# Graph attention on one core: the maxima handed to nodes by products with exchanged operands, two spare products a step, three accumulators

## The diff under test

- The hand-over of maxima to nodes (`hand_over`) has the edges' values as the stationary operand and the one-hot matrix as the moving one, four products accumulated into one [16 H x 128] tile; each edge group has a column block of its own in a zero-filled buffer. ScalarE copies that tile to SBUF (`hand_out`), and one product with the identity turns it back into [128 x 16 H] (`best_of`), which VectorE reduces as before.
- The hand-over is made one step earlier than before, so `end_of` and `onehot_of` on VectorE and `terms_of` on ScalarE move one step earlier; the one-hot ring grows from four to six slots.
- `stream` runs twice a step with one product each, instead of twice with two.
- The sums have three accumulators in PSUM instead of four.
- On VectorE the chain `top_of` goes ahead of `gap_of`.

```diff
@@ constants and buffers
-STREAMED = 4
+    EH, HOT, SUMS = GROUP * 4 * H, 6, 3
-        onehot = sb("onehot", [P, 4, GROUP * P])
+        onehot = sb("onehot", [P, HOT, GROUP * P])
-        ends = sb("ends", [P, 2, GROUP, 4, H])
+        ends = sb("ends", [P, 2, 5 * EH])
+        by_end = sb("by_end", [EH, 2, P])
-        small_ps = [ph.psum(f"small_ps{u}", [P, 512]) for u in range(2)]
+        small_ps, handed_ps = ([ph.psum(f"{x}{u}", [P, 512]) for u in range(2)] for x in ("small_ps", "handed_ps"))
+        sums_ps = [ph.psum(f"sums_ps{u}", [P, 512]) for u in range(SUMS)]
-        sums_ps = [ph.psum(f"sums_ps{u}", [P, 512]) for u in range(4)]
@@ scalar engine
+            def hand_out(j):
+                act.wait_ge(handed, j + 1)
+                if j >= 2:
+                    act.wait_ge(maxed, j - 1)
+                act.copy(by_end[:, j % 2, :], handed_ps[j % 2][0:EH, 0:P]).then_inc(handed_out, 1)
+
-            for j in range(-4, STEPS):
+            for j in range(-5, STEPS):
+                if exists(j + 3):
+                    hand_out(j + 3)
                 if exists(j):
                     weigh(j)
                 if exists(j + 1):
                     factor_of(j + 1)
-                if exists(j + 4):
-                    terms_of(j + 4)
+                if exists(j + 5):
+                    terms_of(j + 5)
                 if exists(j + 3):
                     hot_t_of(j + 3)
@@ tensor engine
-                if j >= 4:
-                    pe.wait_ge(added, j - 3)
+                if j >= SUMS:
+                    pe.wait_ge(added, j - SUMS + 1)
...
-            def best_of(j):
-                pe.wait_ge(onehots, j + 1)
-                pe.wait_ge(ends_made, j + 1)
-                if j >= 2:
-                    pe.wait_ge(bests, j - 1)
-                for k in range(GROUP):
-                    ins = pe.matmul(best_ps[j % 2][:, cols(k, 4 * H)], onehot[:, j % 4, cols(k, P)],
-                                    ends[:, j % 2, k, :, :].rearrange("p q h -> p (q h)"), start=True, stop=True)
-                ins.then_inc(maxed, 1)
-
...
-            for j in range(-3, STEPS):
+            def hand_over(j):
+
+                pe.wait_ge(onehots, j + 1)
+                pe.wait_ge(ends_made, j + 1)
+                if j >= 2:
+                    pe.wait_ge(handed_out, j - 1)
+                for k in range(GROUP):
+                    ins = pe.matmul(handed_ps[j % 2][0:EH, 0:P], ends[:, j % 2, cols(k, EH)],
+                                    onehot[:, j % HOT, cols(k, P)], start=(k == 0), stop=(k == GROUP - 1))
+                ins.then_inc(handed, 1)
+
+            def best_of(j):
+                pe.wait_ge(handed_out, j + 1)
+                if j >= 2:
+                    pe.wait_ge(bests, j - 1)
+                pe.matmul(best_ps[(j + 1) % 2][:, 0:EH], by_end[:, j % 2, :], mem.ident[0:EH, 0:EH], start=True, stop=True
+                          ).then_inc(maxed, 1)
+
+            for j in range(-4, STEPS):
                 if exists(j):
                     sum_of(j)
                 if exists(j + 2):
                     look_up(j + 2)
-                stream(STREAMED // 2)
                 if exists(j + 3):
                     best_of(j + 3)
-                stream(STREAMED // 2)
+                stream(1)
+                if exists(j + 4):
+                    hand_over(j + 4)
+                stream(1)
@@ vector engine
-                chains = [(gap_of, j + 1, 4), (top_of, j + 2, 6), (end_of, j + 3, 4)]
+                chains = [(top_of, j + 2, 6), (gap_of, j + 1, 4), (end_of, j + 4, 4)]
...
-                if exists(j + 3):
-                    onehot_of(j + 3)
+                if exists(j + 4):
+                    onehot_of(j + 4)
```

More of the change, by code:

```diff
@@ L1928, in attend @@
         weighed = sb("weighed", [P, 2, GROUP, H, C + 1])
-        small_ps = [ph.psum(f"small_ps{u}", [P, 512]) for u in range(2)]
+        small_ps, handed_ps = ([ph.psum(f"{x}{u}", [P, 512]) for u in range(2)] for x in ("small_ps", "handed_ps"))
         best_ps, look_ps = ([small_ps[u][:, cols(x, 256)] for u in range(2)] for x in range(2))
+        sums_ps = [ph.psum(f"sums_ps{u}", [P, 512]) for u in range(SUMS)]
         spare_ps = ph.psum("spare_ps", [P, 512])
-        sums_ps = [ph.psum(f"sums_ps{u}", [P, 512]) for u in range(4)]
         landed = [sem(f"landed{r}") for r in range(DEEP)]
         key_loaded = [sem(f"key_loaded{r}") for r in range(DEEP)]
-        (cleared, arrived, freed, term_ins, dists, hots, rels, onehots, turns, scans, backs, ends_made, maxed,
+        (cleared, arrived, freed, term_ins, dists, hots, rels, onehots, turns, scans, backs, ends_made, handed, handed_out, maxed,
          bests, cands, overs, growns, drops, raised, looked, scores, lows, gaps, cuts, factors, weights,
@@ L1938, in attend @@
             sem(x) for x in ("cleared", "arrived", "freed", "term_ins", "dists", "hots", "rels", "onehots", "turns",
-                             "scans", "backs", "ends_made", "maxed", "bests", "cands", "overs", "growns", "drops",
+                             "scans", "backs", "ends_made", "handed", "handed_out", "maxed", "bests", "cands", "overs", "growns", "drops",
                              "raised", "looked", "scores", "lows", "gaps", "cuts", "factors", "weights",
@@ L2051, in sum_of @@
                 pe.wait_ge(act_weighed, j + 1)
-                if j >= 4:
-                    pe.wait_ge(added, j - 3)
+                if j >= SUMS:
+                    pe.wait_ge(added, j - SUMS + 1)
                 for k in range(GROUP):
-                    ins = pe.matmul(sums_ps[j % 4][:, 0:W], onehot[:, j % 4, cols(k, P)],
+                    ins = pe.matmul(sums_ps[j % SUMS][:, 0:W], onehot[:, j % HOT, cols(k, P)],
                                     weighed[:, j % 2, k, :, :].rearrange("p h c -> p (h c)"),
@@ L2127, in top_of @@
                     dve.wait_ge(maxed, j + 1)
-                    dve.tensor_reduce(best[:, u, :], best_ps[u][:, 0:GROUP * 4 * H].rearrange("p (x h) -> p h x", h=H),
+                    dve.tensor_reduce(best[:, u, :], best_ps[1 - u][:, 0:EH].rearrange("p (x h) -> p h x", h=H),
                                       AX.X, ALU.max).then_inc(bests, 1)
@@ L2169, in end_of @@
                     if j >= 2:
-                        dve.wait_ge(maxed, j - 1)
-                    dve.tensor_tensor(ends[:, u, :, :, :],
+                        dve.wait_ge(handed, j - 1)
+                    dve.tensor_tensor(ends[:, u, :].rearrange("p (k c) -> p k c", k=GROUP)[:, :, 0:4 * H]
+                                      .rearrange("p k (q h) -> p k q h", h=H),
                                       back[:, u, 0:GROUP * H].rearrange("p (k h) -> p k h", h=H).unsqueeze(2)
@@ L2184, in onehot_of @@
                 dve.wait_ge(rels, j + 1)
[L2185 to L2188, removed]
+                if j >= HOT:
+                    dve.wait_ge(products, j - HOT + 1)
+                dve.tensor_tensor(onehot[:, j % HOT, :].rearrange("p (k n) -> p k n", n=P),
                                   mem.iota[:, :].unsqueeze(1).broadcast_to([P, GROUP, P]),
@@ L2208, in add @@
                     dve.wait_ge(products, j + 1)
-                    dve.scalar_tensor_tensor(into, into, factor[:, j % 4, :], sums_ps[j % 4][:, 0:W], ALU.mult, ALU.add
+                    dve.scalar_tensor_tensor(into, into, factor[:, j % 4, :], sums_ps[j % SUMS][:, 0:W], ALU.mult, ALU.add
                                              ).then_inc(added, 1)
@@ L2216, in add @@
                     dve.wait_ge(products, j + 1)
-                    dve.tensor_tensor(into, into, sums_ps[j % 4][:, 0:W], ALU.add).then_inc(added, 1)
+                    dve.tensor_tensor(into, into, sums_ps[j % SUMS][:, 0:W], ALU.add).then_inc(added, 1)
             dve.memset(terms[:, :, :], 0.0).then_inc(cleared, 1)
-            for j in range(-4, STEPS + 1):
+            dve.memset(ends[:, :, :], 0.0).then_inc(cleared, 1)
+            dve.wait_ge(cleared, 2)
+            for j in range(-5, STEPS + 1):
                 if exists(j):
                     weigh(j)
-                if exists(j + 4):
-                    rel_of(j + 4)
-                chains = [(gap_of, j + 1, 4), (top_of, j + 2, 6), (end_of, j + 3, 4)]
+                if exists(j + 5):
+                    rel_of(j + 5)
+                chains = [(top_of, j + 2, 6), (gap_of, j + 1, 4), (end_of, j + 4, 4)]
                 for part in range(6):
```

## The computation

```python
def gat_layer(x, src, dst, W, a_src, a_dst, bias, heads, out_ch):
    n = x.shape[0]
    xW = (x @ W).reshape(n, heads, out_ch)
    alpha_s = jnp.sum(xW * a_src, axis=-1)
    alpha_d = jnp.sum(xW * a_dst, axis=-1)
    e = jax.nn.leaky_relu(alpha_s[src] + alpha_d[dst], SLOPE)
    m = jax.ops.segment_max(e, dst, num_segments=n)
    w = jnp.exp(e - m[dst])
    z = jax.ops.segment_sum(w, dst, num_segments=n)
    alpha = w / z[dst]
    out = jax.ops.segment_sum(xW[src] * alpha[:, :, None], dst, num_segments=n)
    return out.reshape(n, heads * out_ch) + bias
h = jax.nn.elu(gat_layer(x, src, dst, W1, a_src1, a_dst1, b1, H, C))
return gat_layer(h, src, dst, W2, a_src2, a_dst2, b2, 1, F_DIM)
```

## Baseline

| | |
|---|---|
| time, median of 3 | 10563.33 us (10555.22 to 10577.23) |
| the profiled execution | 10540.21 us, its span 10538.5 us |
| TensorE busy, whole span | 7300.8 us (69%) |
| VectorE, ScalarE, GpSimd busy | 49%, 28%, 60% |
| first attention layer, 300 us from 8300 us on | TensorE busy 263.14 us, 1547 matmul instructions, granted clock 0.94 |
| second layer, 300 us from 9400 us on | TensorE busy 287.92 us, 1696 matmul instructions, granted clock 0.94 |

### Its profile

One profiled execution on the slowest core, in us unless ns is written; L12 is line 12 of the kernel. 1 busy time (PEld: TensorE's weight loads), 2 busy tenths in 40 slices (PEclk: granted clock), 3 DMA queues, 4 the chain that ended last, 5 costly groups with the idle time before them and its releaser, 6 DMA issues. The chain is left out here.

```text
span 10538.5 us, 147001 instructions
## 1 busy us (share of the span) xinstructions
PE 7300.8 (69%) x30834; PEld 5184.6 (49%) x30834; DVE 5132.1 (49%) x19230; ACT 2933.3 (28%) x8312; POOL 6326.3 (60%) x6501
## 2 busy tenths in 40 slices
PE   0770356688566688677745667867888888699996
PEld 0330244443344443466634454334567777477774
DVE  8337122310245410244442345875367777667776
ACT  0220000012000012000023333444467777355553
POOL 4777777767777767777757774011066555076652
PEclk8885688898777888788977788987989999789998
DMA  1220233344455444444433332000144433154443
GB/s 46 100 99 1 63 103 101 101 136 144 148 162 168 143 133 145 133 124 123 127 97 103 100 102 80 14 9 7 43 140 130 119 110 102 43 153 137 128 119 101
DMA packets 640715, 1090.26 MB, mean 103 GB/s; under 512 B 241840, under 2 KB 321744, under 8 KB 638992
## 3 DMA queue, kind: packets, MB, share of 16 engines
q0 software_dynamic: 275968, 646.67, 22.0%
q1 hardware_dynamic: 364048, 435.89, 12.9%
HBM read 863.36 MB, written 218.68 MB: 103 GB/s over the span
## 5 line engine op out<-in xcount | busy, mean ns | idle before, releaser
L865 POOL DMA_INDIRECT rel_sum_rows<-rel_table,packed x2352 | 2352.2, 1000 | 753.8 <-issue 715.6
L908 PE MATMUL rel_sum_sums_ps<-rel_sum_rows,rel_sum_onehot 128*128 x5856 | 1790.8, 465 | 1419.1 <-ACTq L829 1229.4
L908 PEld LDWEIGHTS rel_sum_sums_ps<-rel_sum_rows,rel_sum_onehot 128*128 128x128 f32 x5856 | 1311.8, 233 | 1810.9 <-issue 1592.0
L607 PE MATMUL rel_product_ps<-rel_w,rel_turned 128*128 128x512 f32 (+1 forms) x3000 | 1272.9, 582 | 306.1 <-DVE rel_out L629 156.7
L1979 POOL DMA_INDIRECT x_nodes<-rows,packed x784 | 775.9, 990 | 645.3 <-POOLq L74 237.7
L1979 POOL DMA_INDIRECT x_nodes<-head_rows,packed x784 | 771.5, 984 | 638.1 <-SPq L1971 324.7
L955 DVE TENSOR_TENSOR acc<-acc,rel_sum_sums_ps 128x256 f32 (+1 forms) x732 | 308.1, 421 | 1686.0 <-PE rel_sum_sums_ps L908 1684.9
L607 PEld LDWEIGHTS rel_product_ps<-rel_w,rel_turned 128*128 128x128 f32 x3000 | 589.5, 201 | 951.6 <-issue 631.4
L2055 PE MATMUL attend_sums_ps<-attend_weighed,attend_onehot 128*128 128x260 f32 (+1 forms) x3904 | 1031.1, 411 | 30.2 <-issue 16.9
L668 POOL DMA_INDIRECT slots<-packed,dst_bucket x784 | 783.8, 1000 | 362.7 <-issue 249.3
L865 POOL DMA_INDIRECT mean_sum_rows<-table,packed x784 | 781.3, 996 | 329.5 <-issue 234.0
(11 more groups left out here) (335 smaller groups left out, 11360.4 us busy)
## 6 DMA issues: line engine op xcount, KB each, us to landing
rel_table<-rel_out SPq DMA_DIRECT2D x600, 256.0 KB
x_nodes<-key_rows SPq DMA_DIRECT2D x392, 256.0 KB
rel_sum_key_row<-key_rows SPq DMA_DIRECT2D x196, 256.0 KB
rel_sum_rows<-rel_table,packed POOLq DMA_INDIRECT x2352
rel_sum_erow<-edge_rows SPq DMA_DIRECT2D x196, 132.0 KB
rel_edge_rows<-in_attr SPq DMA_DIRECT2D x98, 256.0 KB
slots<-packed,dst_bucket POOLq DMA_INDIRECT x784, 2.1
edge_rows<-rel_edge_rows,src_bucket POOLq DMA_INDIRECT x784
```

The lines of the kernel that those rows point to most:

```text
L607: ins = pe.matmul(self.product_ps[c][:, 0:n], self.turned[u][:, cols(k, P)], self.w[:, k, c * 512:c * 512 + n], start=(k == 0), stop=(k == 1))
L865: pool.indirect_dma_start(rows[:, n % (DEEP * GROUP), 0:D], None, table, bass.IndirectOffsetOnAxis(at.packed[:, n, 0:1], 0)).then_inc(land ...
L908: ins = pe.matmul(sums_ps[j % 4][:, 0:width], onehot[:, j % HOTS, cols(k, P)], rows[:, bass.ds(first + k, 1), :].rearrange("p a c -> p (a ...
```

## On the chip

New time over old: 1.0515, so slower.

The changed kernel takes 11098.62 us (median of 4, 11092.72 to 11105.85) against 10559.27 us before: ratio 1.0515, 95% interval 1.0487 to 1.0544, about 539 us slower. The forecast was 11,210 us with a range of 10,830 to 11,700.

The account below looks back on a forecast made before the run. The prediction took a closed loop of hand-over, copy, weighing and sums to bound the attention layers. To 10559.27 us before it added 320 us for longer steps and about 330 for a lower clock: 11,210 us, range 10,830 to 11,700.

Parts of the forecast that it names:

- a serial ring over two engines: Both attention layers: ScalarE's copy (0.28 us) and weighing (2.02 us in the first) would stand between TensorE's hand-over and sums.
- The step at full clock: Attention layers: one step of the changed kernel would take 6.4 us in the first layer, 5.3 us in the second.
- TensorE's part of the first-layer ring: First attention layer: TensorE's own work estimated at 4.0 us a step, from sums, look-up, turning back, spares and hand-over.
- the prediction's account of the step before: First attention layer, kernel before: 5.12 us a step from look-up, spare products, hand-over, sums (about 1.75) and 0.63 us idle.
- The clock term: Attention layers: granted clock falling from 0.94 to 0.8 to 0.85 in the first, 0.9 in the second, adding about 330 us.
- The other side: Attention layers: weighing still hides, TensorE's 4.3 us step sets the pace, time about 10,300 us; chance of faster 0.06.

## Looking back

### Why the prediction was right, and where its terms were off

**The mechanism was right: a serial ring over two engines.** The prediction said that ScalarE's copy of the next hand-over, put ahead of the weighing in its in-order program, ties the weighing to the last real product of TensorE's previous iteration, and that copy and weighing then stand between hand-over and sums. That is the main cause of the measured 539 us. With only the two calls on ScalarE exchanged, so that the weighing comes first and the copy behind it, the kernel took 10528.97 us instead of 11098.62, 570 us less, and TensorE's idle 1.99 us before the sums disappeared from the plain step (a step at full clock and without a register load). The trace of the changed kernel shows both ends of the ring: in the first layer ScalarE waited 607.8 us for hand-overs and TensorE 480.1 us ahead of its sums, where the kernel before had 16.9 us and the kernel with the exchanged calls 73.1. The rest of the change was still in that kernel, so it costs nothing in sum (17 us less than before); its parts were not separated.

**The accumulators were rightly left out of the sum.** With four accumulators instead of three the changed kernel took 11098.56 us (one execution), no difference, with the same 1.99 us wait.

**The step at full clock was mis-sized.** The prediction gave 6.4 us in the first layer and 5.3 in the second, the trace 6.80 and 5.58. By starts, TensorE's part of the first-layer ring, from the sums to ScalarE's copy, is 1.82 + 0.89 + 0.36 + 0.32 + 1.13 = 4.52 us, where 4.0 was reckoned. The sums took 1.82 and not 1.75; the turning back, one product of 64 columns, 0.36 and not 0.2; the single spare product with what follows it 0.32 and not 0.2; the hand-over up to the copy 1.13, where 0.95 was put down to its end. The copy itself was over-reckoned: the weighing starts 0.16 us after it, not 0.28. (The 1.75 us also does not close the prediction's account of the step before: its terms add up to 4.95 us and not to 5.12, since the sums there last 1.92.)

**A term was left out.** The prediction subtracted the average step before (5.44 and 4.94 us) from a plain step after it, and so put what the longer steps add at nothing. In the first layer that is nearly so: the average is 6.83 us against a plain step of 6.80. In the second it is not: two steps in eight take 6.0 to 6.4 us, where ScalarE loads registers, and the average is 5.75 against 5.58. With both errors the average growth of a step was 1.40 and 0.81 us, not 0.96 and 0.36: 536 us in the layers, not 320.

**The clock term, 330 us for a clock of 0.8 to 0.9, was wrong in sign.** It took the stage between the layers, where TensorE is busy 68% at a granted clock of 0.65, as a sign that idle stretches of 2 us lower the clock. In the changed kernel TensorE is busy 71% in the first layer (211.79 of 300 us) and runs at 1.00 there, 0.99 over the whole layer, against 0.94 before. The two errors, 216 us too few in the steps and 330 too many for the clock, largely cancelled, so the total came out 111 us high. That it came so near is luck: without the clock term the same sum gives about 10,880 us, 220 too low.

**What the spare products do depends on the order around them.** The change also took out two of the four spare products of a step. In the kernel before, two instead of four cost 262 us (10808.21 against 10545.97), with the clock down from 0.94 to 0.72 and 0.73 in the stretches read. In the changed kernel, four instead of two cost 304 us (one execution), with 0.86 in the first layer and 1.00 in the second. "Fewer spare products, lower clock" does not order these runs, nor does the busy share of TensorE (92% at 0.72, 71% at 1.00), which the half clock itself raises, since the same products then last longer. What in the rhythm of a step sets the clock stays open; nothing here isolates it. The Trainium skill, page "TensorE: Matmul & The Clock Gate", Part 1, says that "the default state is throttled, and activity releases the throttle", and its table of states has two levels, 1.2 and 2.4 GHz. The steps here do run at two levels: the sums of one step last 1.91 or 3.67 us in the kernel before with two spare products. Taking spare products out of the kernel before fits the quoted sentence, since the clock fell; putting them back into the changed kernel does not, since its first layer fell from 0.99 to 0.86 with more products in it.

**The other side did not come, though its premise was nearly built.** The prediction's best case was that the copy would not hold the weighing back, 4.3 us of TensorE work a step and about 10,300 us. With the copy behind the weighing the step was 4.57 us, but every eighth step took 8.1 us, since ScalarE then stands for 3.81 us where the program loads registers, and the average was 5.17 us. That left 10528.97 us, 17 us below the kernel before.

### What to carry to other kernels

When a result makes a round trip between two in-order engines, write down for each engine's iteration what comes last before the wait and what stands behind it: here a copy of 0.26 us that has to wait, put ahead of unrelated work of 2.02 us in one layer and 0.91 us in the other, cost 570 us over 488 steps. Look for work that needs nothing from the round trip and issue it first. And do not carry a granted clock from one stage to another by busy share: measure it with the new order. Nor compare an average step before with a plain step after: take both as averages.

### What the runs showed of the hardware that was not expected

- TensorE kept a granted clock of 1.00 with a gap of about 2 us in every 6.8 us step of the changed kernel. In the kernel before with two spare products it was granted 0.72, busy 92% of the time, in steps of 4.9 to 7.6 us.
- Two more bf16 products in a step of the changed kernel brought half-clock stretches back in the first layer (0.86), though no wait of TensorE ahead of one of them was longer than 1.8 us; the second layer kept 1.00.
- ScalarE stands 3.81 us at one register-loading point in eight steps; that it is the loading is read from its place in the program, and was not tested alone.
